# SSM stage of a two-layer recurrent kernel in blocks per half-unit, the chunk-end decay moved from x to B, two barriers per batch item taken out

## The diff under test

The four chunks of a unit are no longer interleaved one by one with the projections. Each kind of small matmul is one block per unit: all parts inside the chunks, then all parts from the states, then all updates. The updates become two matmuls per chunk, one per head, of 64 columns each, on the two halves of the array's columns; the states get seven places in place of two, so a unit's states are stepped together. The decay to the chunk's end is multiplied onto B before its transpose (bTw, from a third table dec_w that GpSimd makes by doubling products and that is spread from DRAM like the others) in place of x after its transpose. The barriers after FFN 1 and after the SSM phase are replaced by waits for single events, and the start of the output projection is laid over the end of the last unit. The sums over W_out are made by VectorE during FFN 1 of the first batch item and summed over partitions by two matmuls with ones. Event waits follow, and the ring of the output projection's inputs has three places, not four.

```diff
-PHASES = 7
+PHASES = 5
...
-        att_state = fixed("att_state", [P, 2, P + 1])
-        ssm_state = fixed("ssm_state", [P, 2, P])
+        ssm_state = fixed("ssm_state", [P, STATES, P])
...
+        wdec = shared("wdec", [P, HALF])
         ssm_early_end = nc.sbuf_base
+        bT = shared("bT", [P, HALF])
+        bTw = shared("bTw", [P, HALF])
...
-                    if b == 0 and k == 1:
-                        sp.dma_start(w_out[:], a["w_out"]).then_inc(w_out_in, 16)
-                    if b == 0 and k == SHARED_TILES:
-                        sp.wait_ge(affine_copy, 1)
-                        sp.dma_start(affine_dram, affine_rows[:]).then_inc(affine_out, 16)
-                        sp.wait_ge(affine_out, 16)
-                        sp.dma_start(affine[:], affine_dram.partition_broadcast(P)).then_inc(affine_in, 16)
...
+                sp.wait_ge(suffix_step, SUFFIX * (b + 1))
+                sp.dma_start(dec_dram[2], dec_w[:]).then_inc(dec_out, 16)
+                sp.wait_ge(dec_out, 48 * (b + 1))
...
+                        sp.wait_ge(s_bw.sem, s_bw.done(u - 1))
+                        for k in range(2):
+                            sp.dma_start(wdec[64 * k:64 * k + 64, :],
+                                         dec_dram[2, 2 * h + k:2 * h + k + 1, toks].broadcast_to([64, HALF])).then_inc(wdec_in, 16)
+                        sp.wait_ge(s_st.sem, s_st.done(STATES * (n - 1) + (3, STATES - 1)[hf]))
...
+                def decay_suffix():
+
+                    w = dec_w[:].rearrange("p (c t) -> p c t", t=P)
+                    pool.wait_ge(s_dec.sem, s_dec.done(b))
+                    nc.gpsimd.memset(w[:, :, P - 1:P], 1.0)
+                    nc.gpsimd.tensor_copy(w[:, :, 0:P - 1], dec_t[:].rearrange("p (c t) -> p c t", t=P)[:, :, 1:P]).then_inc(suffix_step, 1)
+                    for k in range(SUFFIX - 1):
+                        reach = 1 << k
+                        pool.wait_ge(suffix_step, SUFFIX * b + k + 1)
+                        nc.gpsimd.tensor_tensor(w[:, :, 0:P - reach], w[:, :, 0:P - reach], w[:, :, reach:P], ALU.mult).then_inc(suffix_step, 1)
+                decay_suffix()
                 raw = w_raw[:, 0:KT * XZBC].rearrange("p (k c) -> p k c", k=KT)
                 split_lo(split_ssm(b, 0), w_in[0][1][:], raw, w_in[0][0][:])
-                end_phase(pool, b, 4)
...
-                end_phase(pool, b, 5)
-
-                pool.wait_ge(affine_in, 16)
+
...
+                last = 2 * HP * (b + 1) - 1
+                if b == 0:
+                    pe.wait_ge(affine_sum, 2 * NT)
+                    pe.wait_ge(s_mt.sem, s_mt.done(2 * last + 1))
+                    for x in range(2):
+                        mm = nc.tensor.matmul(ps[:, 4, x * DM:(x + 1) * DM], ones[:], affine[:, x, :], start=True, stop=True)
+                    mm.then_inc(affine_mm, 1)
+                pe.wait_ge(s_btok.sem, s_btok.done(last))
+                pe.wait_ge(s_cp.sem, s_cp.done(last))
+                pe.wait_ge(s_xtok.sem, s_xtok.done(last))
+                pe.wait_ge(s_z.sem, s_z.done(last))
                 for hf in range(2):
+                    if hf == 1:
+                        pe.wait_ge(s_yg.sem, s_yg.done(last))
+                        pe.wait_ge(p_var.sem, p_var.done(b))
+                        pe.wait_ge(affine_copy, 1)
...
-                    if b == 0 and c == NC // 2:
-                        pe.wait_ge(w_out_in, 16)
-                        for t in range(NT):
-                            mm = nc.tensor.matmul(ps[0:2, 0, 0:DM], gamma_beta[:, t, :], w_out[:, t, :], start=(t == 0), stop=(t == NT - 1))
-                        mm.then_inc(affine_mm, 1)
...
-                end_phase(pe, b, 4)
...
                 def b_turn(u):
-                    pe.wait_ge(s_b.sem, s_b.done(u))
-                    turn(0, bT[:]).then_inc(s_trb.sem, 1)
+                    pe.wait_ge(s_bw.sem, s_bw.done(u))
+                    turn(0, bTw[:]).then_inc(s_trb.sem, 1)
...
-                def ssm_update(u, m, c):
-                    if c % 4 == 0:
-                        pe.wait_ge(s_btok.sem, s_btok.done(u))
-                        pe.wait_ge(s_xw.sem, s_xw.done(u))
-                    if c == NC - 1:
+                def unit_updates(u):
+
+                    pe.wait_ge(s_btok.sem, s_btok.done(u))
+                    pe.wait_ge(s_xtok.sem, s_xtok.done(u))
+                    pe.wait_ge(s_st.sem, s_st.done(state_index(u - 1, 3)))
+                    for j in range(4 - u % 2):
+                        for h in range(2):
+                            q = slice(64 * h, 64 * h + 64)
+                            mm = nc.tensor.matmul(ps[q, 7, j * 64:(j + 1) * 64], b_tok[:, j, q], x_tok[:, j, q], start=(j == 0), stop=True,
+                                                  skip_group_check=True)
+                    mm.then_inc(s_up.sem, 1)
+
+                def unit_intra(u):
+
+                    pe.wait_ge(s_xtok.sem, s_xtok.done(u))
+                    pe.wait_ge(s_mt.sem, s_mt.done(2 * u + 1))
+                    pe.wait_ge(s_yg.sem, s_yg.done(u - 1))
+                    for j in range(4):
+                        toks = slice(j * P, (j + 1) * P)
+                        for h in range(2):
+                            q = slice(64 * h, 64 * h + 64)
+                            mm = nc.tensor.matmul(ps[q, 6, toks], x_tok[:, j, q], mt1[:, h, toks], start=(j == 0), stop=(u % 2 == 0 and j == 0),
+                                                  skip_group_check=True)
+                    mm.then_inc(s_i.sem, 1)
+
+                def unit_from_states(u):
+
+                    pe.wait_ge(s_cp.sem, s_cp.done(u))
+                    for j in range(4):
+                        c = 4 * (u % 2) + j
+                        if c == 0:
+                            continue
+                        pe.wait_ge(s_st.sem, s_st.done(state_index(u, j - 1)))
+                        mm = nc.tensor.matmul(ps[:, 6, j * P:(j + 1) * P], ssm_state[:, c - 1, :], cTp[:, j * P:(j + 1) * P], start=False, stop=True,
+                                              skip_group_check=True)
+                    mm.then_inc(s_y.sem, 1)
+
+                def ssm_unit(u):
+
+                    ahead = u < 2 * HP * (b + 1) - 1
+                    if ahead:
+                        project_x(u + 1)
+                        project_b(u + 1)
+                        x_turn(u + 1)
+                    unit_intra(u)
+                    if not ahead:
+                        project_z(u)
+                        unit_from_states(u)
                         return
-                    pe.wait_ge(s_st.sem, s_st.done(m - 1))
-                    nc.tensor.matmul(ps[:, 7, 0:P], b_tok[:, c, :], xw[:, c, :], start=True, stop=True).then_inc(s_up.sem, 1)
-
-                def ssm_outputs(u, m, c):
-                    toks = slice(c % 4 * P, (c % 4 + 1) * P)
-                    if c % 4 == 0:
-                        pe.wait_ge(s_xtok.sem, s_xtok.done(u))
-                        pe.wait_ge(s_mt.sem, s_mt.done(2 * u + 1))
-                        pe.wait_ge(s_yg.sem, s_yg.done(u - 1))
-                    for h in range(2):
-                        q = slice(64 * h, 64 * h + 64)
-                        nc.tensor.matmul(ps[q, 6, toks], x_tok[:, c, q], mt1[:, u % 2, h, toks], start=True, stop=False, skip_group_check=True)
-                    if c % 4 == 0:
-                        pe.wait_ge(s_cp.sem, s_cp.done(u))
-                    pe.wait_ge(s_st.sem, s_st.done(m - 1))
-                    nc.tensor.matmul(ps[:, 6, toks], ssm_state[:, c % 2, :], cTp[:, c * P:(c + 1) * P], start=False, stop=True,
-                                     skip_group_check=True).then_inc(s_y.sem, 1)
-
-                def ssm_unit(u):
-
-                    ahead = u < 2 * HP * (b + 1) - 1
-                    for j in range(4):
-                        c, m = 4 * (u % 2) + j, 4 * u + j
-                        if ahead and j == 0:
-                            project_x(u + 1)
-                        if ahead and j == 1:
-                            project_c(u + 1)
-                            x_turn(u + 1)
-                        if ahead and j == 2:
-                            project_b(u + 1)
-                        if j == 3:
-                            project_z(u)
-                            if ahead:
-                                b_turn(u + 1)
-                        ssm_update(u, m, c)
-                        ssm_outputs(u, m, c)
-                        if ahead and j == 2:
-                            unit_scores(u + 1)
+                    project_c(u + 1)
+                    b_turn(u + 1)
+                    unit_from_states(u)
+                    project_z(u)
+                    unit_scores(u + 1)
+                    unit_updates(u + 1)
 
                 u = 2 * b * HP
+                for hf in range(2):
+                    pe.wait_ge(f_hid.sem, f_hid.done(2 * (b * NF + NF - 1) + hf))
```

(185 more changed lines are left out.)

78 lines of the change are left out of this document (40 added, 38 removed).

## The computation

```python
def _L1_attn_ref(x, W_in, W_out, gamma, beta, D):      # H, P, N = 32, 64, 64
    zxbca = x @ W_in.T
    x_t, z_t, b_t, c_t, a_log = jnp.split(zxbca, [...], axis=-1)
    decay = jnp.exp(-jnp.exp(a_log))
    def step(states, inp):
        xt, bt, ct, dec = inp
        states = states * dec[:, :, None, None] + xt[..., None] * bt[:, :, None, :]
        yt = jnp.einsum('bhpn,bhn->bhp', states, ct) + xt * D
        return (states, yt)
    ...
    y = y * jax.nn.silu(z_t)
    y = (y - mu) * jax.lax.rsqrt(var + EPS) * gamma + beta
    return y @ W_out.T
# layer: x = x + _L1_attn_ref(layernorm(x)) * silu(_L1_ffn_ref(layernorm(x)))
```

## Where the time went without the edit

| | |
|---|---|
| median of three runs | 1886.28 us |
| profiled execution, its own time | 1878.73 us |
| its span | 1877.0 us |
| busy over the span | PE 1740.0 us (93%), DVE 1228.1 (65%), ACT 752.1 (40%), POOL 682.6 (36%) |
| chain that ended last | PE 70%, DVE 10%, POOL 7%, issue 5%, ACT 5% |
| 660 to 860 us (inside the SSM phase of batch item 0) | PE 200.00, DVE 162.28, ACT 74.02, POOL 103.98 us busy; clock 1.00 |
| 485 to 502 us (end of FFN 1) | PE 15.27, DVE 10.69, POOL 3.02 us busy; clock 0.98 |
| 502 to 520 us (start of the SSM phase) | PE 15.75 us busy; clock 0.83 |
| 880 to 885 us (barrier after the SSM phase) | PE 0.87 us busy |
| 885 to 895 us (start of the output projection) | PE 7.32 us busy; clock 0.56 |
| VectorE between 660 and 860 us | scans 1320 ns each, x weighting 2141 ns, state steps 279 ns (two per chunk), decayed scores 681 ns, C decay 692 ns, skip 748 ns |

### Its profile

How to read it: one execution, slowest core, us unless ns; L and a number is a source line. 1 busy time by engine, 2 the same in 40 slices (tenths; PEclk the granted TensorE clock), 3 DMA queues, 4 the chain that set the end, 5 groups by cost and what they waited for, 6 DMA issues and landing times.

```text
span 1877.0 us, 28890 instructions
## 1 busy us (share of the span) xinstructions
PE 1740.0 (93%) x10712; PEld 1419.1 (76%) x10712; DVE 1228.1 (65%) x2039; ACT 752.1 (40%) x1379; POOL 682.6 (36%) x482
## 2 busy tenths in 40 slices
PE   5997999898999999998969969998989999999988
PEld 2886677787777777776948857777877777777778
DVE  4233788654578877887743348885545788878857
ACT  3333454333433333333634334543343333333335
POOL 0353443100035555454414534341001455555534
PEclk9998999999999999999979999999999999999989
DMA  3332010001222222221023320000022222222200
GB/s 110 94 118 112 18 35 1 1 1 63 78 86 94 90 91 91 91 90 34 13 68 99 112 100 17 35 1 1 1 85 70 89 91 93 91 92 91 90 18 24
DMA packets 50014, 120.94 MB, mean 64 GB/s; under 512 B 6082, under 2 KB 10692, under 8 KB 49236
## 3 DMA queue, kind: packets, MB, share of 16 engines
q1 hardware_dynamic: 49876, 119.10, 19.3%
HBM read 116.39 MB, written 2.69 MB: 63 GB/s over the span
## 4 chain that ended last, share of the span: by engine, by line
PE 70%; DVE 10%; POOL 7%; issue 5%; ACT 5%; DMA 2%; SPq 1%; POOLq 0%; DVEq 0%; ACTq 0%
PE ps L531 28%; PE ps L588 6%; PE ps L862 6%; PE ps L612 5%; PE ps L858 5%; PE ps L838 4%; PE ps L800 3%; PE ps L848 3%; POOL silu_g L441 3%; PE ps L567 2%; POOL rb L459 2%; POOL fw_lo L426 2%; PE ps L717 2%; PE ps L718 2%; PE ps L698 2%
## 5 line engine op out<-in xcount | busy, mean ns | idle before, releaser
L417 POOL TENSOR_TENSOR w_in_lo<-w_raw,w_in_hi 128x1024 fp32r<-128x1024 f32 x32 | 76.6, 2394 | 449.1 <-ACT w_in_hi L906 449.1
L531 PE MATMUL ps<-xnT_hi,w_in_hi 128*128 128x512 f32 x512 | 226.9, 443 | 3.9 <-DVEq L320 3.9
L531 PE MATMUL ps<-xnT_hi,w_in_lo 128*128 128x512 f32 x512 | 203.6, 398 | 0.0
L531 PE MATMUL ps<-xnT_lo,w_in_hi 128*128 128x512 f32 x512 | 202.6, 396 | 0.0
L1633 DVE SCALAR_TENSOR_TENSOR ssm_state<-ssm_state,pdec,ps 64x64 f32<-64x64 f32 x448 | 125.2, 279 | 106.1 <-PE ps L848 100.6
L459 POOL TENSOR_TENSOR rb<-ra,rb 128x512 f32<-128x512 f32 x80 | 118.1, 1476 | 200.0 <-DVE rb L1475 199.9
L1596 DVE TENSOR_TENSOR_SCAN lmat<-dec,ident 128x512 f32<-128x512 f32 x128 | 170.6, 1333 | 3.9
L1291 DVE TENSOR_TENSOR hid<-ps,silu_g 128x512 f32<-128x512 f32 (+1 forms) x80 | 55.2, 690 | 171.2 <-POOL silu_g L441 106.5
L493 POOL TENSOR_TENSOR yt<-yg,sz 128x512 f32<-128x512 f32 x64 | 81.7, 1277 | 226.2 <-DVE yg L1642 226.2
L531 PE MATMUL ps<-xnT_hi,fw_hi 128*128 128x512 f32 x312 | 126.9, 407 | 8.6 <-DVE fw_lo L1309 3.9
L1605 DVE TENSOR_TENSOR xw<-x_tok,lmat 128x512 f32<-128x512 f32 x64 | 128.8, 2013 | 6.0 <-issue 0.4
(11 more groups left out here) (188 smaller groups left out, 4600.7 us busy)
## 6 DMA issues: line engine op xcount, KB each, us to landing
dec<-dec_dram SPq DMA_DIRECT2D x64, 512.0 KB, 3.7
w_raw<-in_w_in SPq DMA_DIRECT2D x32, 512.0 KB, 4.4
pdec<-dec_dram SPq DMA_DIRECT2D x128, 128.0 KB, 2.9
fw_raw<-in_fw SPq DMA_DIRECT2D x40, 384.0 KB, 3.1
w_out<-in_w_out SPq DMA_DIRECT2D x3, 2048.0 KB, 8.8
w_raw<-in_w_qkv SPq DMA_DIRECT2D x8, 768.0 KB, 4.3
comb<-comb_dram SPq DMA_DIRECT2D x8, 512.0 KB, 3.6
w_out<-in_w_o SPq DMA_DIRECT2D x2, 2048.0 KB, 10.2
```

The source lines that it names most:

```text
L531: mm = nc.tensor.matmul(out, left(l, k), right(r, k), start=(j == 0), stop=(j == len(steps) - 1))
```

## Timing with the edit

Run time went down by 4.4%.

The kernel after takes 1801.8 us (median of four runs, 1799.22 to 1803.97). Beside the kernel before on the same chip, 1885.47 us, the ratio is 0.9557 (0.9537 to 0.9576): 83.7 us less.

A forecast was written before the change was run, and what follows sets the result against it. The prediction took TensorE to bound the kernel in the SSM phase. 67 us from cheaper small matmuls there plus 28 us from the barriers made 95 us less, so 1791 us, with a range of 1755 to 1835 us.

The forecast's parts named there:

- the first term: SSM phase: cheaper small matmuls and fewer changes between long and short ones save 1.05 us per unit, 67 us over 64 units.
- The step on the blocks: SSM phase, per unit: as blocks, the inside part takes 1.1 us instead of 1.5, the state part 1.0 instead of 1.7.
- The step on the updates: SSM phase, per unit: updates become 14 instructions of 64 columns at the scores' 0.07 us, 1.0 us instead of 0.8.
- The step on switches: SSM phase, per unit: fewer changes between long and short matmuls gain perhaps 0.15 us.
- The barrier term: Barriers after the SSM phase and after FFN 1: removal gives 10 and 4 us per batch item, 28 us in all.
- The sums over W_out: Moved out of the first phase, gaining 3 us there, and adding VectorE work in FFN 1, losing 3 us.

## Review

### Why the prediction was right, and where its terms were off

The forecast was 1791 us, 95 us less than before, from two terms: 67 us in the SSM phase by cheaper small matmuls, and 28 us from the two barriers per batch item. The measured gain was 83.7 us (1801.8 us, ratio 0.9557). Direction and size held; the first term was too small, the second somewhat too large, and what the change added at the same places was missed. These errors went opposite ways, so that the total came within 11 us is in part luck.

**The main cause: fewer changes of the array's layout in the SSM phase.** TensorE bounds this phase; its pieces stand end to end before and after, and a unit (two heads, 512 tokens, 64 of them) fell from 11.65 to 10.32 us. That is 1.33 x 64 = 85 us, as much as the whole gain. Some 1.06 of the 1.33 us are layout: three changes from halves to the whole array fewer, at 0.2 us each, and 0.46 us less for the inside parts in one block. The updates on halves give 0.2, and 0.1 is work left out, the state part of an even unit's first chunk, which multiplied a state of zeros (rounded figures, their sum is 0.04 above 1.33). Making the four chunks' parts pair by pair again, in one place with nothing long between them, took 64.7 us back (1861.85 us), 56 of them by the trace of the SSM phase: the two small matmuls then cost 0.37 and 0.42 us per chunk as in the kernel before. In blocks the inside parts took 1.02 us for four chunks (four times 0.37 before) and the state parts 0.89 (four times 0.42 before; 0.67 for three). Most of the cost is paid where the array goes from halves to the whole: a projection right behind a block on halves takes 1.60 us, behind whole-array work 1.40, and with the updates on the whole array those 0.2 us moved ahead of the updates. The Trainium skill, TensorEngine Tiling (Array Packing), Tiling Modes, states that changing the tiling mode drains TensorE. This case's traces agree for the change between halves and the whole: it costs 0.2 us, and the weight loads stood for 0.17 us ahead of each of 119 state parts of the kernel before. Before, each unit had five changes from halves to the whole array (one per chunk and one after the scores), now two. Each start of a run on halves adds some 0.15 us more: four instructions of inside parts took 0.37 us, eight 0.59 and sixteen 1.02, which is 0.054 each and 0.15 once.

**The step on the blocks.** It read 1.1 us for the inside parts (1.02 measured) and 1.0 for the state parts (0.78 measured) from rates that the old chain showed. The sizes were near, but the reason given for the state parts was not the one that the runs show. It was that the operands no longer change each time; yet in the block each state part has operands of its own and takes 0.22 us, and with the inside parts between them again it takes 0.42. What costs is the change of layout. The forecast also added a start (the first projection behind the inside parts pays it now) and counted four state parts in each unit, where an even unit has three.

**The step on the updates missed in its direction.** It took the cost per instruction of the 128-column scores, 0.07 us, for 14 instructions of 64 columns, and so forecast 1.0 us instead of 0.8. They took 0.61 us for 16 and 0.50 for 12, 0.56 on the mean: 0.028 for each further instruction, half of what 128 columns take, and some 0.17 once. The 0.07 us of the scores had held that fixed part, and columns enough to double the rest. With one whole-array matmul per chunk the kernel took 18.3 us more (1815.54 us).

**The step on switches was the wrong way round for the projections.** It gave 0.15 us per unit as a gain from fewer changes between long and short matmuls. The four projections went from 5.76 to 6.00 us, as two of them now stand behind a block on halves, where it was one. Against the forecast the unit won 0.08 us more on the inside parts, 0.22 on the state parts and 0.44 on the updates, and lost 0.39 on the projections. The forecast's sum, 1.05 us, had its parts rounded up by 0.07. That leaves 0.28 us net (1.33 against 1.05), 18 us in all, by which the first term was too small.

**The barrier term was right in kind and too large.** It had 14 us per batch item, 10 for the barrier after the SSM phase and 4, with no working given, for the one after FFN 1. With both barriers back the kernel took 22.8 us more (1819.96 us), 11.4 per item: 6.6 at the one after the SSM phase, where 10 was forecast, and 3 to 6 at the one after FFN 1, where 4 was. In place of one stand of 6.8 us TensorE waits 0.5, 1.1 and 1.5 us ahead of the first three tiles, and from the third on it runs ten microseconds at a granted clock of 0.90; with the barrier it was 0.77, and before the change 0.56 in the ten microseconds that hold the start.

**What the prediction didn't see.** It took the load of the third decay table, and GpSimd's products that make it, as free. From the end of layer 0's output projection to the scores of the SSM phase's second unit the kernel after takes 16 us more in one item and 10 in the other, although a barrier went. Two causes were shown. First, the weights of the second head pair stand in the in-order queue behind a table that waits for VectorE; ScalarE and then TensorE wait for them. With that load moved ahead the first unit shrank from 16.7 to 10.3 us, and the time fell by 7.0 us to 1790.2. Second, GpSimd's seven products (14.55 us) slow VectorE instructions beside them, one of them from 0.69 to 2.35 us, by less than the 2.08 us of one product, just where FFN 1 starts and TensorE waits for them; without them the kernel took 1790.4 us, 9.0 less. The Trainium skill, GPSIMD Engine Reference, Specifications, says that GpSimd shares its SBUF interfaces with VectorE, with contention for instructions in a 2-port perf mode or with two SBUF inputs. The trace agrees on the second: the two with two inputs from SBUF became slow, and one with an input from PSUM kept its 0.68 us. A small copy with one SBUF input was slow too, 0.60 against 0.16 us; whether it ran in such a mode no run shows.

**The sums over W_out.** Forecast were 3 us gained in the first phase and 3 lost in FFN 1. The start, up to the first matmuls of FFN 0, took 9.8 us less, since its chain had run through the 2 MB load of W_out (11.03 us) and the 32 instructions behind it (9.11 us). In FFN 1 of item 0 the chain ran through VectorE's sums for 5.8 us; the timed run without fifteen of the sixteen terms gave 2.7 us, not separable from nothing.

The effects at the start of the SSM phase don't add up to the stretch exactly, and 4.6 us in item 1's layer 0 were not explained. That the decay moved from x to B plays no part in the time was argued from VectorE not being on the chain, and not tried.

### What to carry to other kernels

Where TensorE alternates between tiles of the array and the whole array, group the matmuls by layout and count the changes: here 0.87 us of an 11.2 us unit went with the alternation alone. After such a gain look at the first iteration as well as at the steady one: a new load with a wait of its own, put into an in-order queue, can hold back a later load that had no reason to wait. Work moved to an idle GpSimd isn't free while VectorE's instructions beside it read two operands from SBUF and sit on the chain.

### What was new about the hardware

- The change from halves of the array to the whole costs TensorE 0.2 us: 1.60 against 1.40 us for six 512-column matmuls, 0.42 against 0.22 us for a state part right behind matmuls on halves and inside a block of state parts.
- Two-instruction fp32 matmuls of 64 columns on alternate column halves take 0.61 us for 16 and 0.50 for 12, those of 128 columns 0.37 us for 4, 0.59 for 8 and 1.02 for 16, at a granted clock of 1.00: 0.028 and 0.054 us per further instruction, and 0.15 to 0.17 us once per block.
- VectorE's fw_lo (128 x 512, two SBUF inputs) took 2.35 us beside GpSimd's products and 0.69 us without; the 1.66 us between are less than one product (2.08 us).
